# GATv2 attention loops: two extra matmuls per front and 26 per stop, into PSUM columns that nobody reads

## The edit

`keep_busy` makes `n` bf16 matmuls of 128 stationary columns (`ones_b`, 96 rows) and `512 - lo` moving columns (`bz`). In a front two of 256 columns go to columns 256 to 511 of the front's own bank, behind the transposes and ahead of the wait for the one-hot. In a stop 12, 5 and 9 of 512 columns go to banks 2 and 3. Nothing reads what they write, and nobody waits for them by a semaphore of their own.

```diff
--- before.py
+++ after.py
@@ -666,6 +666,7 @@
                 pe.wait_ge(xt_done, AHEAD + zk - 1)
                 for e in range(2):
                     pe.transpose(xt_ps(r)[:, e * P:(e + 1) * P], xg[:, s, e, 0:P], ident[:])
+                keep_busy(4 + r, PAIR, 2)
                 if isinstance(b, tuple):
                     b = blocks_from(pe, b[0], b[1], 1)[0]
                 pe.wait_ge(oht_done, AHEAD + mk + 1)
@@ -673,6 +674,11 @@
                     last = pe.matmul(xt_ps(r)[0:2 * C, 0:PAIR], x4[:, bass.ds(b, 1), part, :].rearrange("p o c -> p (o c)"),
                                      oht[:, s, :], start=(part == 0), stop=(part == 1))
                 last.then_inc(front_done, 1)
+
+            def keep_busy(bank, lo, n):
+
+                for _ in range(n):
+                    pe.matmul(psum[:, bank, lo:512], ones_b[:], bz[:].rearrange("p l z -> p (l z)")[:, 0:512 - lo], start=True, stop=True)
 
             def zed(l, zn, r):
 
@@ -731,13 +737,16 @@
                 for k in range(2 * J):
                     last = pe.transpose(lt_ps[:, k * P:(k + 1) * P], lg[:, k].rearrange("p c h -> p (c h)"), ident[:])
                 last.then_inc(c_lt, 1)
+                keep_busy(2, 0, 12)
                 pe.wait_ge(c_ends, q + 1)
                 pe.matmul(psum[0:H, 6, 0:4 * CH], sel_h[:], ends[:].rearrange("p a c -> p (a c)"),
                           start=True, stop=True).then_inc(c_ch, 1)
+                keep_busy(3, 0, 5)
                 if more:
                     early_fronts(l, g + 1, (0,))
                 pe.wait_ge(c_car, q + 1)
                 pe.matmul(psum[:, 7, 0:2 * CH], sel_ht[:], carry[:, :, 0:CH], start=True, stop=True).then_inc(c_bk, 1)
+                keep_busy(2, 0, 9)
                 if more:
                     early_fronts(l, g + 1, (1,))
                 pe.wait_ge(c_t, q + 1)
```

## What the kernel has to compute

```python
def gatv2_layer(x, Wl, bl, Wr, br, att, bias, src, dst, n):   # n = 6250, H = 8, C = 32
    xl = (x @ Wl + bl).reshape(n, H, C)
    xr = (x @ Wr + br).reshape(n, H, C)
    e = leaky_relu(xl[src] + xr[dst], 0.2)
    logits = einsum('ehc,hc->eh', e, att)
    m = segment_max(logits, dst)
    p = exp(logits - m[dst])
    denom = segment_sum(p, dst)
    alpha = p / (denom[dst] + 1e-16)
    out = segment_sum(xl[src] * alpha[:, :, None], dst)
    return out.mean(axis=1) + bias
```

## Baseline

| | |
|---|---|
| median of 3 runs | 7839.44 us (7828.39 to 7840.36) |
| the profiled execution's own time | 7792.61 us |
| its span | 7790.8 us |
| TensorE busy (matmuls) | 5955.8 us, 76% |
| VectorE busy | 5732.5 us, 74% |
| ScalarE busy | 3364.5 us, 43% |
| GpSimd busy | 4202.8 us, 54% |
| granted TensorE clock, 130 to 2010 us (layer 1) | 0.84 |
| 2055 to 4000 us (layer 2) | 0.84 |
| 4000 to 6080 us (layer 3) | 0.82 |
| 6080 to 7790 us (message layer) | 0.97 |

### Profiler output for the unedited kernel

One profiled execution on the slowest core, in us unless ns is written; L12 is line 12 of the kernel. 1 busy time (PEld: TensorE's weight loads), 2 busy tenths in 40 slices (PEclk: granted clock), 3 DMA queues, 4 the chain that ended last, 5 costly groups with the idle time before them and its releaser, 6 DMA issues.

```text
span 7790.8 us, 154930 instructions
## 1 busy us (share of the span) xinstructions
PE 5955.8 (76%) x29320; PEld 4375.7 (56%) x29321; DVE 5732.5 (74%) x11545; ACT 3364.5 (43%) x10977; POOL 4202.8 (54%) x4714
## 2 busy tenths in 40 slices
PE   0578787877657778877775788777777599898997
PEld 0355555555535555555553555555555477777776
DVE  7477777777747777777774777777777788788887
ACT  0144444445314444444531444444454244444444
POOL 1655555553255555555325555555542477676675
PEclk8688888888768988888876888888887799999999
DMA  2322222222032222222203222222220111111111
GB/s 88 81 55 58 58 59 58 59 60 42 0 70 55 58 58 60 58 58 58 44 0 67 55 57 58 58 59 57 57 49 0 43 32 34 32 34 32 33 33 28
DMA packets 637496, 379.75 MB, mean 49 GB/s; under 512 B 496381, under 2 KB 574430, under 8 KB 637022
## 3 DMA queue, kind: packets, MB, share of 16 engines
q1 hardware_dynamic: 516702, 214.38, 11.5%
q0 software_dynamic: 120704, 164.41, 11.1%
HBM read 314.45 MB, written 18.02 MB: 43 GB/s over the span
## 4 chain that ended last, share of the span: by engine, by line
PE 44%; DVE 18%; issue 17%; DVEq 9%; another core or an unknown queue 8%; DMA 1%; SPq 1%; ACT 1%; POOL 0%; ACTq 0%; POOLq 0%
PE psum L700 13%; PE psum L836 5%; PE psum L850 5%; PE psum L688 4%; PE psum L684 4%; PE psum L673 3%; PE psum L686 3%; DVE u L1229 3%; DVE acc L1259 3%; DVE px L1248 2%; DVEq L376 2%; PE psum L668 2%; DVEq L1054 2%; PE psum L853 2%
## 5 line engine op out<-in xcount | busy, mean ns | idle before, releaser
L531 POOL DMA_INDIRECT xg<-table,idx x2808 | 2826.0, 1006 | 2156.3 <-issue 833.1
L700 PE MATMUL psum<-px,oh 128*128 128x272 f32 x5616 | 1812.9, 450 | 475.2 <-DVE acc L1259 396.3
L1229 DVE SCALAR_TENSOR_TENSOR u<-psum,atts 128x512 f32<-128x512 f32 x1482 | 1019.2, 688 | 1263.4 <-remote 719.5
L700 PEld LDWEIGHTS psum<-px,oh 128*128 128x128 f32 x5616 | 1038.2, 206 | 968.6 <-DVE acc L1259 550.7
L684 PE MATMUL psum<-wz_hi,xt 128*128 x2964 | 1364.7, 460 | 60.8 <-ACT xt L954 49.7
L894 ACT CAST xt<-psum 128x256 fp32r<-128x256 f32 x1404 | 518.9, 370 | 1812.3 <-remote 851.5
L580 POOL DMA_INDIRECT xg<-table,idx x936 | 911.4, 974 | 453.9 <-issue 323.7
L668 PE MATMUL psum<-ident,xg 128*128 128x128 f32 x2808 | 645.2, 316 | 626.3 <-ACT xt L894 352.2
L1238 DVE TENSOR_REDUCE lg<-u 128x528 f32 (+1 forms) x1404 | 978.9, 697 | 132.1 <-issue 83.2
L883 ACT ACTIVATE dist<-iota_f,ndloc 128x128 f32<-128x128 f32 x2808 | 975.0, 394 | 45.1 <-PE psum L700 6.9
L1248 DVE TENSOR_TENSOR px<-xs,pg 128x528 f32 (+1 forms) x1404 | 982.0, 700 | 10.2 <-issue 9.4
(11 more groups left out here) (278 smaller groups left out, 7607.4 us busy)
## 6 DMA issues: line engine op xcount, KB each, us to landing
dr<-dlocs SPq DMA_DIRECT2D x468, 192.0 KB
xg<-table,idx POOLq DMA_INDIRECT x3744
xs<-xg SPq DMA_DIRECT2D x468, 96.0 KB
at<-w_rows SPq DMA_DIRECT2D x156, 192.0 KB
fl<-flags SPq DMA_DIRECT2D x30, 576.2 KB
flags<-fl SPq DMA_DIRECT2D x10, 576.2 KB, 3.1
table<-hn SPq DMA_DIRECT2D x3, 784.0 KB, 6.4
table<-gate SPq DMA_DIRECT2D x3, 784.0 KB, 10.6
```

The lines of the kernel that those rows point to most:

```text
L531: nc.gpsimd.indirect_dma_start(out=xg[:, s % S6, t, 2 * C:5 * C], out_offset=None, in_=table, in_offset=bass.IndirectOffsetOnAxis(ap=idx[: ...
L700: last = pe.matmul(agg_ps(r), oh[:, s % 3, e, :], px[:, s % 3, e, :], start=(e == 0), stop=(e == 1))
L1229: op.scalar_tensor_tensor(u[:, r, :, :, 0:C], z_ps(r, 0, HC).rearrange("p e (h c) -> p e h c", h=H), 0.0, atts[:, bass.ds(l, 1), :].rearra ...
```

## A guess before measuring

TensorE was taken to bind the attention loops at the lower clock, and TensorE, VectorE and the gathers together at full clock. Costs of 150 us against savings of 250 us gave -100 us: 7740 us, between 7570 and 7930.

## Measured

Change in run time: +0.87%.

The changed kernel takes 7904.41 us (median of 10 runs, 7883.27 to 7930.04), the kernel before beside it 7833.92 us. The ratio is 1.0087, with a 95% interval of 1.0066 to 1.0109: slower by 70 us. Its profiled execution has a span of 7880.8 us.

A forecast was written before the change was run, and what follows sets the result against it.

The forecast's parts named there:

- TensorE's pace sets the time at the lower clock, and 10 us there lose 3.7 us: Attention loops: TensorE binds at the lower clock; 10 us there lose 3.7 us, about 720 us over 1950 us.
- The other half of that step: Attention loops at full clock: TensorE, VectorE and the gathers bind together, with a step of 2.43 us.
- Up to 0.05 us per step at full clock: Fronts at full clock: the two added matmuls cost up to 0.05 us per step, 50 us in all.
- 350 steps at the lower clock with a pair of 0.43 us each: Fronts at the lower clock: the added pair is mostly exposed in some 350 steps, costing 100 us.
- The fillers in the stops save 4 us in each of 27 stops: Stops and the steps behind them: mostly at full clock, about 4 us saved net per stop, 110 us in all.
- the five delay the chain by about 1 us: Each stop: the five matmuls between the twelve and the nine delay the chain by about 1 us.
- the nine, priced as hidden in a wait of 2.10 us: Each stop: nine matmuls of 512 columns take 1.9 us at full clock, inside a wait of 2.10 us.
- They spare a quarter of the low clock in the loops: Attention loops: the fillers spare a quarter of the rest of the time lost to the low clock, 140 us.
- The other side as I named it: Clock still falls behind stalls, fillers only lengthen TensorE's work: about 7950 us; slower by over 0.2% had chance 0.3.

## Review

### Why the prediction was wrong

**The main cause.** TensorE's own pace does not set the time of the attention loops, so a faster clock bought nothing there, while 14 of the 26 matmuls in a stop hold back work that others wait for. A body of six steps takes about 20 us, before and after, where TensorE needs 14.5 us at full clock (15.8 with the extra matmuls); the rest are waits that come with the two gathers of a step. With the second gather of each step left out a body took 14.6 us and the kernel 6602.6 instead of about 7863 us, with TensorE at the full clock in these loops and nothing added. Extra columns are mostly hidden in these waits: two of 256 columns per front, without those in the stops, are 285 us of TensorE's time in the 27 loops behind a stop, and the loops grew by 14 us. In a stop, 14 of the 26 extra matmuls stand ahead of the first two fronts of the next group, whose end releases GpSimd's gathers: with the stops' matmuls alone the third gather came 12.4 instead of 10.4 us behind the stop's transposes, the group never made that up, and the kernel took 49 us more; with only the 12 ahead of the long wait it took no more (ratio 1.0003). The two matmuls of a front cost 59 us alone, and more of that in the stops than in the loops. Where the time went in the traces, each against the trace of the kernel before (one execution each; the spread between groups makes a sum over the loops good to some 15 us):

| what was added | 27 stops | 27 loops behind them | all up to the message layer | kernel time more than beside it |
|---|---|---|---|---|
| only 12 in a stop | +1 us | +13 | +16 | 7 |
| two of 8 columns per front | +3 | +20 | +23 | 23 |
| two of 256 per front | +30 | +14 | +50 | 59 |
| all 26 in a stop | +17 | +52 | +68 | 49 |
| the whole change | -10 | +76 | +76 | 70 |
| four of 256 per front | +46 | +20 | +73 | 75 |

A stop counts from its transposes to the next aggregate, a loop from there to the next stop. With the whole change the third gather of a group came 1.7 us later than before and the 49th 2.3 us: 27 times that is 61 us.

**"TensorE's pace sets the time at the lower clock, and 10 us there lose 3.7 us."** This is the step that failed. That TensorE makes 32 matmuls in 10 us at 0.50 and 51 at 1.00 is right, but I turned it into time as if TensorE bound the loops. The chip granted 1.2 GHz for 1603 instead of 2047 us, 444 us less, worth 164 us by that price; the kernel lost 70 us. The clue was in the profile before: a step of TensorE at full clock was 2.43 us, and the loops made one in 3.3 us. The rest was waits of TensorE for ScalarE and VectorE, such as the idle 3.9 us before 1321 us, while these waited for TensorE's own earlier result; the low clock came behind such waits (0.66 in the 10 us from 1320 us). It was a symptom: with one gather per step the clock was 0.99 in the loops with nothing added, and 1.2 GHz in the 27 loops behind a stop fell from 751 to 22 us. The other half of that step, that TensorE, VectorE and the gathers bind together at full clock, failed too: TensorE needs 14.5 us of a body of 20 us and twelve gathers 15.1 us. The Trainium skill describes in "TensorE: Matmul & The Clock Gate", section "HAM oscillation — how this bites in real kernels", a kernel in which waits for DMA between bursts of matmuls bring the clock down again and again, and the unhidden wait is a larger item than the clock. The run with one gather agrees in that the low clock went with the waits; but of TensorE's waits in the kernel before only 12, 182 us, ended with a gather's landing, one of them of 101 us.

**"Up to 0.05 us per step at full clock."** Mis-sized by four: the step grew by 0.22 us, the full time of two matmuls of 256 columns. I counted the 0.21 us of idle time ahead of the aggregate as slack. It was still 0.20 us with the extra matmuls in place, so no other engine's work had been waited for there. That error is mostly hidden in the full kernel and stands open with one gather per step, where the change cost 213.7 us. The other part of the cost, 350 steps at the lower clock with a pair of 0.43 us each, was priced rightly for a pair (4.47 to 4.90 us) but not for its number: 71 steps ran at 1.2 GHz throughout, against 1047 at 2.4 GHz.

**"The fillers in the stops save 4 us in each of 27 stops."** The clock came as forecast: time at 1.2 GHz from the stop's transposes to the group's first aggregate fell from 384 to 59 us over the 27 stops. The gain was 0.4 us a stop (18.6 to 18.2 us). This was the term of 110 us, and 27 times 0.4 us is 10 us. The other term, "the five delay the chain by about 1 us", saw the delay and not what it holds up, the first fronts and with them the gathers; and the nine, priced as hidden in a wait of 2.10 us, stand ahead of a front that is made before that wait.

**"They spare a quarter of the low clock in the loops."** With the whole change 1.2 GHz in the loops fell from 751 to 682 us, with the fronts' two alone to 582 us, a quarter less. No run shows time gained by it, for the reason above.

**The other side as I named it**, fillers that only lengthen TensorE's order of work, had the right sign and 7950 us. The clock did not stay down, though, and most of the longer order of work was hidden; it was the delay of a group's first fronts that cost.

**Open.** It is shown that the length of the loops hangs on the second gather of a step, and not how. GpSimd's own time isn't the limit: a gather takes 1.26 us with its issue when nothing holds it, and the loops make one in 1.67 us. Nor are late rows: "Perfetto Trace Analysis" of the Trainium skill, section "DMA Instruction — SWDGE (GPSIMD)", says that a row of this kind ends when the descriptors are written and not when the data have landed, but by the counts of the semaphores that are on record the data had landed a median of 12.5 us before TensorE used them. What the trace shows is that ScalarE and VectorE were released late after the end of TensorE's matmuls by its rows (6 us in the stall that released VectorE at 1320.84 us), an end that the profile models, and that these waits are gone with one gather per step. Why is open, as is whether it goes with the number of gathers or with the bytes, of which the kernels with one gather move fewer too. Open is also why a group keeps a delay of its first gathers although no engine is full.

The costs of fronts and stops do not add up (59 + 49 against 70). The table places the difference in the stops: 30 and 17 us more alone, 10 us less together, while the loops' 14 and 52 us nearly add up to 76. Together the stops ran at the full clock (1.2 GHz for 59 us in all 27, against 425 us with the fronts' matmuls alone and 134 us with the stops' alone), which may be why; no run isolates it.

### What to carry to other kernels

A low granted clock is worth fixing only where TensorE would finish sooner and something would be waiting for it: divide the length of a loop by its steps and compare that with the step of the engine in its best stretch, before pricing the clock. If the two differ by a third, as here, look for the wait behind it, as it may cause the low clock too. The idle time of an engine that works all through a loop grows with the loop and names no cause by itself: compare where in the loop the time went. Extra work put into a wait must end inside it and must not stand ahead of anything that others wait for; here the 12 matmuls that met this cost nothing that could be measured, and 14 that did not cost some 40 us.

### What the runs showed of the hardware that was not expected

- A gap of 0.20 us ahead of the weight load behind a front stayed when 0.22 us of matmuls was put in front of it, so this idle time in TensorE's timeline was no room for work.
- Matmuls of 8 columns instead of 256 lengthened a step by only 0.03 us for two (2.42 to 2.45 us), weight loads of 128 columns included.
- With one gather per step 100 us held 574 matmuls at 0.99 with 99.7% busy: nearly all falls of the clock in the loops went with the waits that the second gather brings.
- With two gathers per step ScalarE and VectorE started, in one stall, 6.1 us after the end by its row of the TensorE matmul that they waited for (1314.77 to 1320.87 us); VectorE's idle time before its first work on a `zed` was 1263 us in the kernel, and 100 us with one gather per step.
